# Two convolution tiles from one shared product: an audio tower on one core

## What was changed

For layers one to three, tiles t and t+1 are now one unit. Before, they were six products: w0 x(2t) + w1 x(2t+1) + w2 x(2t+2) and w0 x(2t+2) + w1 x(2t+3) + w2 x(2t+4). Now the middle input makes one product with w0+w2, which both tiles share, and the outer taps act on differences: w0 (x(2t) - x(2t+2)) + w1 x(2t+1), and w1 x(2t+3) + w2 (x(2t+4) - x(2t+2)). That is five products. VectorE makes the two differences and, out of the banks, adds the shared product to each tile; ScalarE copies the shared product out of its bank once, in place of a copy of each tile. The seven units of layers one to three hold 14 of the 18 slots. The other four layers' tiles, and the shared products, get a bank of their own, which the first layer's tiles use too.

The order of the work is written anew by units. VectorE's chains (the inverse deviation, the first layer's, LayerNorm of attention) are cut into three or two pieces placed between its other work; attention's pieces 4 to 8 run one iteration later. The pipeline over the layers is four pairs deep instead of five. The store of the output goes in 16 transfers instead of 8.

```diff
--- before.py
+++ after.py
...
-SLOTS = [(1, 0), (1, 1), (1, 2), (2, 2), (1, 3), (1, 4), (2, 3), (1, 5), (4, 0), (1, 6), (1, 7), (7, 0),
-         (2, 0), (3, 0), (2, 1), (6, 0), (3, 1), (5, 0)]
...
+UNITS = [(1, 0), (2, 0), (2, 2), (4, 0), (6, 0), (1, 2), (1, 4), (1, 6), (3, 0), (5, 0), (7, 0)]
+TURN = {1: 0, 2: 1, 3: 1, 4: 2, 5: 2, 6: 3, 7: 3}
+LAST = [[(2, 0), (2, 2), (4, 0), (6, 0)], [(3, 0), (5, 0), (7, 0)], [(4, 0), (6, 0)], [(5, 0), (7, 0)],
+        [(6, 0)], [(7, 0)]]
+PAIRED = 3
+def slots_of(unit):
+    layer, t = unit
+    return [(layer, t), (layer, t + 1)] if layer <= PAIRED else [unit]
+SLOTS = [x for unit in UNITS for x in slots_of(unit)]
 NS = len(SLOTS)
...
-DEPTH = 5
+DEPTH = 4
...
-EXTRA = {0: "z", 1: "s", 2: "b", 3: "a0", 4: "l0 e0 e1", 5: "e2 e3 a1", 6: "a2", 7: "", 8: "l1 e4 e5", 9: "e6 e7 a3",
-         10: "a4", 11: "l2 e8 e9", 12: "e10 e11 a5", 13: "a6", 14: "", 15: "l3 e12 e13", 16: "e14 e15 a7", 17: "a8"}
-KINDS = {"z": "zmm", "s": "psum", "b": "pbc", "l": "l0", "e": "l0_gelu", "a": "att"}
...
+EXTRA = {0: {"first": "z", "early": "c-2 c-1 n-0 n-1", "mid": "a4"},
+         1: {"early": "n-2", "even": "c0 c1", "half": "y", "late": "s"},
+         2: {"early": "q0", "even": "c2 c3", "mid": "q1 a5", "last": "q2"},
+         3: {"first": "a6", "mid": "c4 c5 n00", "last": "n01 b"},
+         4: {"mid": "x6 n02"},
+         5: {"early": "c6 a7", "half": "w", "even": "c7"},
+         6: {"half": "a8", "even": "c8 c9", "mid": "a0"},
+         7: {"early": "x0", "half": "c10 c11 n10", "mid": "n11"},
+         8: {"half": "n12", "even": "c12 c13", "mid": "a1"},
+         9: {"mid": "c14 a2 c15"},
+         10: {"mid": "a3"}}
+KINDS = {"z": "zmm", "y": "prod", "s": "psum", "q": "rsqrt", "b": "pbc", "w": "xnorm", "a": "att", "x": "ln",
+         "n": "newton", "c": "colsum"}
...
-def order(first, last, with_next):
+def order(first, with_next):
     out = []
...
+    def extra(u, where):
+        for word in EXTRA[u].get(where, "").split():
+            what, arg = KINDS[word[0]], word[1:]
+            before = arg[0:1] == "-" or what in ("att", "ln") and int(arg) >= LATE_ATT
+            if before and first or what in PREP and not with_next:
+                continue
+            if what == "newton":
+                out.append((what, (-1 if before else int(arg[0]), int(arg[1]))))
+            else:
+                out.append((what, int(arg or 0)))
+    def bcast(k):
+        if k >= 0 or not first:
+            out.append(("bcast", k))
+    evictions = []
+    for u, unit in enumerate(UNITS):
+        k = UNIT_AT.index(u)
+        extra(u, "first")
+        if unit[0] <= PAIRED:
+            out.append(("odd", k))
+            extra(u, "early")
+            out.append(("mid", k))
+            extra(u, "half")
+            out += evictions + [("even", k)]
+            extra(u, "even")
+            bcast(k - LAG)
+            extra(u, "mid")
+            out.append(("second", k))
+            extra(u, "late")
+            evictions = []
+            if u in L0_AFTER and with_next:
+                out.append(("l0", L0_AFTER[u]))
+                evictions = [("l0_gelu", n) for n in range(GROUPS * L0_AFTER[u], GROUPS * (L0_AFTER[u] + 1))]
+            out += evictions[:2] + [("square", k + 1)]
+            evictions = evictions[2:]
+            bcast(k + 1 - LAG)
+        else:
+            bcast(k - LAG)
+            extra(u, "mid")
+            out += evictions + [("single", k)]
+            evictions = []
+        extra(u, "last")
     return out
...
+        def tile(layer, r):
+            src = {1: act0, 2: act1, 3: act2}[layer]
+            R = {1: 16, 2: 8, 3: 4}[layer]
+            return src[:, r % R, :, r // R:r // R + Q]
+        def wide(a):
+            return a.rearrange("p (b q) -> p b q", b=2)
...
+        def source(layer, r, k):
+            if layer == 1:
+                return (r - 1) % RES0 + 1
+            return made(layer - 1, r % {2: 8, 3: 4}[layer], k) + 3
...
+            def share(i, k):
+                act.wait_ge(shared_ready, i * (NP // 2) + added_before(k) // 2 + 1)
+                if not (isinstance(i, int) and i * NP + added_before(k) == 0):
+                    act.wait_ge(added, i * NP + added_before(k))
+                nc.scalar.activation(shared, ps_c[:, 0:N], ACT.Identity).then_inc(c_done, 1)
             def squares(i, k):
                 T = i * NS + k
-                n = SPREAD.get(slot_of(k)[0], N)
-                act.wait_ge(y_ready, T + 1)
-                nc.scalar.activation(sq[:, k % 2, 0:n], ps_y[:, k % 2, 0:n], ACT.Square).then_inc(sq_done, 1)
-                act.wait_ge(norm_done, T + 1)
-                nc.scalar.activation(ycp[:, k % YCOPIES, 0:n], ps_y[:, k % 2, 0:n], ACT.Identity).then_inc(ycopy_done, 1)
+                layer, _ = slot_of(k)
+                n = SPREAD.get(layer, N)
+                if layer > PAIRED:
+                    act.wait_ge(y_ready, T + 1)
+                    act.wait_ge(norm_done, T + 1)
+                    nc.scalar.activation(ycp[:, k % YCOPIES, 0:n], ps_c[:, 0:n], ACT.Identity).then_inc(c_done, 1)
+                    act.wait_ge(c_done, i * NU + unit_at(k) + 1)
+                else:
+                    act.wait_ge(added, i * NP + added_before(k) + 1)
+                if not (isinstance(T, int) and T < 2):
+                    act.wait_ge(summed, T - 1)
+                nc.scalar.activation(sq[:, k % 2, 0:n], ycp[:, k % YCOPIES, 0:n], ACT.Square).then_inc(sq_done, 1)
...
+            def differences(i, k):
+                layer, t = slot_of(k)
+                at_d = diff_place(k)
...
+                counts = [source(layer, 2 * t + d, k) for d in (0, 2, 4)]
+                if layer == 1:
+                    dve.wait_ge(l0_gelu, i * RES0 + max(counts))
+                elif not isinstance(i, int) or i * NS + max(counts) > 2:
+                    dve.wait_ge(gelu_done, i * NS + max(counts))
+                for a in range(2):
+                    nc.vector.tensor_tensor(wide(diff[:, at_d, a, :]), tile(layer, 2 * t + 4 * a), tile(layer, 2 * t + 2),
+                                            ALU.subtract).then_inc(diff_ready, 1)
+            def add_shared(i, k, first):
+                dve.wait_ge(y_ready, i * NS + k + 1)
+                dve.wait_ge(c_done, i * NU + unit_at(k) + 1)
+                dve.wait_ge(norm_done, i * NS + k + 1)
+                nc.vector.tensor_tensor(ycp[:, k % YCOPIES, :], ps_y[:, 0 if first else 1, 0:N], shared,
+                                        ALU.add).then_inc(added, 1)
...
+            def product(bank, w, rows, start, stop):
+                return mm(wide(bank), w, rows, start=start, stop=stop)
+            def odd(i, k):
                 layer, t = slot_of(k)
...
+                need(i, layer, 2 * t + 1, k)
+                if not isinstance(i, int) or i * NP + added_before(k) > 0:
+                    pe.wait_ge(added, i * NP + added_before(k) - 1)
+                product(ps_y[:, 0, 0:N], wcv[:, TAP0[layer] + 1, :], tile(layer, 2 * t + 1), True, False)
+            def middle(i, k, evicted):
+                layer, t = slot_of(k)
+                need(i, layer, 2 * t + 2, k)
+                c_free(i, k, evicted)
+                product(ps_c[:, 0:N], wmid[:, layer - 1, :], tile(layer, 2 * t + 2), True, True).then_inc(shared_ready, 1)
+            def c_free(i, k, evicted):
+                if not isinstance(i, int) or i * NU + unit_at(k) > 0:
+                    pe.wait_ge(c_done, i * NU + unit_at(k))
+                pe.wait_ge(l0_gelu, evicted)
+            def even(i, k):
+                layer, t = slot_of(k)
+                pe.wait_ge(diff_ready, i * NP + added_before(k) + 1)
+                product(ps_y[:, 0, 0:N], wcv[:, TAP0[layer], :], wide(diff[:, diff_place(k), 0, :]),
+                        False, True).then_inc(y_ready, 1)
+            def second(i, k):
+                layer, t = slot_of(k)
+                need(i, layer, 2 * t + 3, k)
+                if not isinstance(i, int) or i * NP + added_before(k) > 0:
+                    pe.wait_ge(added, i * NP + added_before(k))
+                product(ps_y[:, 1, 0:N], wcv[:, TAP0[layer] + 1, :], tile(layer, 2 * t + 3), True, False)
+                pe.wait_ge(diff_ready, i * NP + added_before(k) + 2)
+                product(ps_y[:, 1, 0:N], wcv[:, TAP0[layer] + 2, :], wide(diff[:, diff_place(k), 1, :]),
+                        False, True).then_inc(y_ready, 1)
+            def single(i, k, evicted):
+                layer, _ = slot_of(k)
+                n = SPREAD[layer]
...
+                last = max(made(layer - 1, x, k) for x in ((0, 1) if layer == 4 else (0,)))
+                c_free(i, k, evicted)
                 if not isinstance(i, int) or i * NS + last >= 0:
                     pe.wait_ge(gelu_done, i * NS + last + 3)
...
+                for x, (t, a) in enumerate(rows):
+                    ins = product(ps_c[:, 0:n], wcv[:, TAP0[layer] + t, :], a, x == 0, x == len(rows) - 1)
```

(236 more changed lines are left out.)

278 lines of the change are left out of this document (109 added, 169 removed).

## The computation

```python
CONVS = [(128, 10, 5)] + [(128, 3, 2)] * 4 + [(128, 2, 2)] * 2
h = x[:, None, :]
for w, g, b, s in zip(conv_ws, ln_gs, ln_bs, strides):
    h = _conv1d(h, w, s)                       # 'VALID'
    h = _fp32_layernorm(h over channels, g, b) # eps 1e-5
    h = gelu(h)                                # exact
out = _fp32_layernorm(h, fln_g, fln_b) @ proj_w + proj_b
h = out + attention(_layernorm(out))           # linear: q (k^T v), no softmax
h = h + mixture(_layernorm(h))                 # common experts by argmax, unique experts for the dropped tokens
```

## The kernel as it stood

| | before |
|---|---|
| time, median of 3 | 3063.16 us (3062.16 to 3063.95) |
| profiled execution | 3063.12 us, span 3061.3 us, mean granted clock 0.946 |
| TensorE busy | 2741.0 us, 90% |
| VectorE busy | 1312.3 us, 43% |
| ScalarE busy | 1453.0 us, 47% |

### One profiled run, no edit

One profiled execution on the slowest core, in us unless ns is written; L12 is line 12 of the kernel. 1 busy time (PEld: TensorE's weight loads), 2 busy tenths in 40 slices (PEclk: granted clock), 3 DMA queues, 4 the chain that ended last, 5 costly groups with the idle time before them and its releaser, 6 DMA issues.

```text
span 3061.3 us, 51156 instructions
## 1 busy us (share of the span) xinstructions
PE 2741.0 (90%) x16516; PEld 1536.7 (50%) x16517; DVE 1312.3 (43%) x3802; ACT 1453.0 (47%) x2667; POOL 181.0 (6%) x216
## 2 busy tenths in 40 slices
PE   4999999999999999999999999999999863599970
PEld 2444444444444444444444444444444432589970
DVE  2444444444444444444444444444444444463341
ACT  1455555555555555555555555555555320123320
POOL 1000000000000000000000000000000000303412
PEclk8999999999999999999999999999999865699995
DMA  4000000000000000000000000000000003212212
GB/s 124 5 5 6 6 5 4 4 4 4 4 4 4 4 4 4 4 4 4 4 4 4 4 4 4 4 5 6 6 0 1 1 0 110 81 37 79 81 45 67
DMA packets 59427, 57.63 MB, mean 19 GB/s; under 512 B 12504, under 2 KB 55352, under 8 KB 59264
## 3 DMA queue, kind: packets, MB, share of 16 engines
q1 hardware_dynamic: 53248, 44.59, 5.3%
q0 software_dynamic: 6144, 12.59, 1.4%
HBM read 35.61 MB, written 21.53 MB: 19 GB/s over the span
## 4 chain that ended last, share of the span: by engine, by line
issue 83%; PE 10%; POOL 2%; DVE 1%; SPq 1%; DMA 1%; POOLq 0%; DVEq 0%; ACT 0%
PE ps_r L1271 2%; PE ps_l L1271 2%; PE ps_l L1261 1%; PE ps_l L1262 1%; PE ps_y L1261 1%; PE ps_y L1262 1%; POOL pool L514 1%; POOL trs L486 1%; SPq L424 0%; DMA pool<-in_w 0%; PE ps_a L1235 0%; SPq L425 0%; PE ps_v L1251 0%; POOL pool L475 0%; PE ps_v L1252 0%
## 5 line engine op out<-in xcount | busy, mean ns | idle before, releaser
L1123 PE MATMUL ps_y<-pool 128*128 128x500 f32 (+2 forms) x3264 | 1557.7, 587 | 13.5 <-ACT pool L561 10.6
L561 ACT ACTIVATE pool<-pool,aff_sb 128x500 f32<-128x500 f32 (+2 forms) x555 | 428.3, 772 | 890.2 <-DVE pool L759 890.1
L1123 PEld LDWEIGHTS ps_y<-pool 128*128 128x128 f32 x3264 | 542.1, 191 | 522.4 <-issue 461.7
L759 DVE TENSOR_TENSOR pool<-pool,ps_r 128x500 f32<-128x500 f32 (+1 forms) x591 | 360.5, 610 | 836.5 <-PE ps_r L1148 832.8
L549 ACT ACTIVATE pool<-ps_y 128x500 f32<-128x500 f32 (+1 forms) x591 | 308.8, 523 | 73.2 <-PE ps_y L1123 73.2
L1148 PEld LDWEIGHTS ps_r<-parts,select_sb 128*128 128x128 bf16 x2364 | 169.7, 97 | 288.5 <-issue 271.4
L551 ACT ACTIVATE pool<-ps_y 128x500 f32<-128x500 f32 (+1 forms) x591 | 313.5, 530 | 0.0
L542 ACT ACTIVATE pool<-ps_l,aff_sb 128x500 f32<-128x500 f32 x384 | 281.1, 772 | 0.0
L1137 PE MATMUL ps_v<-pool,mean_sb 128*32 128x125 f32 (+2 forms) x4728 | 234.8, 270 | 23.7 <-ACT pool L549 23.7
L1148 PE MATMUL ps_r<-parts,select_sb 128*128 128x125 bf16 (+2 forms) x2364 | 215.4, 213 | 13.8 <-DVE parts L748 8.3
L486 POOL TENSOR_TENSOR trs<-tv,mhalf 128x1 f32<-128x1 f32 x74 | 40.7, 550 | 2514.9 <-DVE tv L686 2514.9
(11 more groups left out here) (224 smaller groups left out, 2843.0 us busy)
## 6 DMA issues: line engine op xcount, KB each, us to landing
pool<-in_xt SPq DMA_DIRECT2D x480, 19.5 KB
xs_dram<-zrow SPq DMA_DIRECT2D x31, 192.0 KB, 2.8
pool<-xs_dram SPq DMA_DIRECT2D x62, 96.0 KB
pool<-in_w SPq DMA_DIRECT2D x8, 576.0 KB
yc_dram<-pool SPq DMA_DIRECT2D x34, 96.0 KB
pool<-in_w SPq DMA_DIRECT2D x8, 384.0 KB
out_dram<-h SPq DMA_DIRECT2D x8, 372.0 KB
yu_dram<-pool SPq DMA_DIRECT2D x28, 96.0 KB
```

The costliest lines, as they stand in the source:

```text
L561: nc.scalar.activation(dst, src, ACT.Identity if layer == 7 else ACT.Gelu, bias=aff_sb[:, 1, layer:layer + 1], scale=aff_sb[:, 0, layer:la ...
L759: nc.vector.tensor_tensor(nrm[:, k % 2, 0:n], ycp[:, k % YCOPIES, 0:n], ps_r[:, 0:n], ALU.mult).then_inc(norm_done, 1)
L1123: last = mm(ps_y[:, k % 2, 0:n].rearrange("p (b q) -> p b q", b=2), wcv[:, TAP0[layer] + tap, :], rows[tap], start=(tap == 0), stop=(tap = ...
```

## Timing with the edit

Run time went down by 8.2%.

The changed kernel takes 2810.47 us (median of 4 runs, 2808.69 to 2818.0) against 3063.3 us: 0.918 of the time, 95% interval 0.9163 to 0.9197, 253 us less. The forecast was 2910 us, with 2868 us as the lower bound: the direction was right, the size was not. The profiled execution was the longest of the four, 2818.0 us.

What follows compares the result with a forecast made beforehand. TensorE was taken to bound the loop: removing products worth 186 us gives about 2877 us, and 30 to 60 us of waiting, partly replacing old idle time, leads to 2910 us, 8 in 10 between 2868 and 2975 us.

Steps and rivals of the forecast that it cites:

- TensorE bounds the loop: Main loop: TensorE busy 224.83 of 230 us, idle 1.7 us of a 73.4 us pair; VectorE 104.06, ScalarE 129.31 us.
- A product costs 0.83 us: TensorE, 500 columns: seven units per pair each lose one of six products, 5.8 us per pair, 186 us over 32 pairs.
- VectorE's added work of 18.8 us per pair: Two differences and two additions per unit at 0.67 us each; VectorE at 52 of 67.6 us stays below TensorE.
- about 2 us per pair of waiting for it: TensorE waits 0.3 us per unit for differences and VectorE's in-order loop; 30 to 60 us per run, including chain-piece units.
- the 2877 us: Whole kernel: the forecast time with the products removed and nothing else moved, before any added waiting.
- units with a chain piece wait more: Loop units holding a piece of a chain: some waiting above 0.3 us, within the 30 to 60 us for the run.
- If nothing else moved: Whole kernel: only the removed products, 186 us, change the time, giving about 2877 us.
- The end of the loop and the experts I take as unchanged: Behind the main loop: the loop's end and the experts were forecast to take the same time as before.
- idle time would lower the granted clock: Loop: VectorE at 77% stalls TensorE over 6 us per pair, lowering the clock; about 3100 us; chance of slower 0.05.

## Looking back

### Why the prediction fell short

The main cause of the outcome: the gain of 253 us has two parts, and the forecast held only the first. With the sixth product issued again in each unit the changed kernel took 2927.62 us. So the removed products are worth 117 us, net of the waits that come with them, and the rest of the edit is worth 135 us more, while carrying the added VectorE work. By the two profiles 101 us of that lie in 26 pairs of rows in the loop, 27 us between the loop and the experts, and some 10 us ahead of these pairs and behind. In the loop the largest cause that a run shows is the order of TensorE's work: taking the column sums (the sums of the squares over the channels) apart again cost 39 us. What the shallower pipeline, the added bank and ScalarE's seven copies less per pair have of the 135 us, no run took apart.

- That TensorE bounds the loop: held. It is busy for 98% of a stretch of the loop in the kernel before and for 97% in the changed one.
- A product costs 0.83 us, seven per pair 5.8 us, 186 us in all: the price held, as a gross one. Put back, the seven products took 3.75 us of a pair. About 1.1 us of the difference is in the list of TensorE's waits (12.8 us in 475 us, and 4.7 us with the products put back); the other 1 us is in no list.
- VectorE's added work of 18.8 us per pair, and about 2 us per pair of waiting for it: held. Without the differences a pair is 1.88 us shorter and the kernel takes 2755.42 us, 55 us less. But the forecast of 2910 us had put only 33 us of waiting on the 2877 us, from a range of 30 to 60; that made it too low, where the missing order made it too high. A remark that units with a chain piece wait more was right in kind: with two of VectorE's three sorts of chain in one piece (the inverse deviations and the first layer's) the kernel takes 58 us more. Without the cutting the waits would have been about double.
- "If nothing else moved": this is the step that failed. The sum counted instructions and waits, and took the order of TensorE's groups as free. Of the 7.67 us that a pair lost (73.42 to 65.75 us), 3.75 us are the products, net. The other 3.92 us came with six products in each unit:
  - 1.4 us are the visits to the column sums. They are of another array shape (128*32) than the convolutions (128*128), and TensorE now goes to them 11 times in a pair in place of 18, at 0.20 us each: with the seven adjacent pairs of sums taken apart the kernel took 39 us more. In the kernel before, the sums of two slots issued together took 56 us off, with the same instructions, and come to 0.2 us a visit too, once a wait (0.7 us per pair) and falls of the clock in that run are taken out.
  - About 0.9 us are waits of the old kernel. TensorE waited 10.3 us in 475 us of the loop before, 1.6 us per pair and nearly all of it on ScalarE, and 0.7 us per pair in the changed kernel with the product put back. Whether the order or ScalarE's seven copies less removed them was not tried.
  - Some 1.6 us are left (3.92 - 1.42 - 0.9), and their cause stays open. One seam of the same kind is in the traces: a convolution product also takes 0.94 us behind the first layer's products (32*128), four times in a pair; now a spreading product stands there, and hands over after 0.23 us as elsewhere. That is 0.4 us at most, a reading that no run tested.
- "The end of the loop and the experts I take as unchanged": failed too. From the last repeat in the loop to the first product of the experts there were 363.5 us and now 330.9 us, 33 us less. With the product put back it took 336.6 us, so 27 us of that are not the products; whether the order there or the shallower pipeline, wasn't tried. The experts themselves and the end took 5 us less.
- That idle time would lower the granted clock, the road to a slower kernel: the clock did fall in the loop, but for 3.4 us at a time, and the mean of a pair is only 0.5 us above an undisturbed one (66.24 against 65.75 us).

### What to carry to other kernels

When an engine is the bound and always busy, its order is a cost as well: read on its timeline what each group costs from start to next start beside different neighbours, and count the changes of neighbour that an edit adds or removes, as one counts instructions. Put work of a different array shape together, and price work taken off TensorE net of what it must then wait for. An engine that works in order and is busy for 70 to 75% of the time, as VectorE here, can still have no room at the place of a long chain: cut the chain between the operations that others wait for.

### What the runs showed of the hardware

The granted clock of the changed kernel falls to half (1.2 GHz) for 3.4 us, eight times in 26 pairs of the loop, though TensorE is busy nearly all the time; in the kernel before it held 2.4 GHz through these pairs. Stretches of the changed kernel (us, then busy us of PE, PEld, DVE, ACT, POOL, granted clock, DMA share, GB/s):

```profile
785.50:1178.10 392.60, 379.70 (x2461) 190.25 (x2462) 291.56 (x708) 236.53 (x409) 6.59 (x12) 1.00 0.02 5
1178.10:1181.50 3.40, 3.40 (x18) 2.18 (x10) 0.47 (x1) 2.66 (x6) 0.00 (x0) 0.51 0.00 0
1181.50:1311.20 129.70, 125.41 (x816) 62.60 (x814) 96.92 (x236) 77.26 (x133) 2.20 (x4) 1.00 0.02 5
```

The next fall comes at 1311.2 us, two pairs behind the first. Ahead of both TensorE was busy for 97% of the time, and it was busy throughout the 3.4 us. Both come at the same place of a pair: under 3 us behind a wait of 0.5 us, and behind short attention products, some of 64 rows. The kernel before was busy for 98% of its stretch and had no such fall; with the sums of two slots issued together it had 13 in 26 pairs, the one at 420.1 us right behind a wait of 1.0 us. What sets them off these runs don't show.
